# Forget gates in two planes, their sum by a transfer, and the order of a row's work on ScalarE, TensorE and VectorE

## The edit

The forget gate of a row is stored as two planes of 64 channels instead of one tile of 128. ScalarE writes the first plane a second time, into the sum tile, and a GpSimd transfer adds the second plane to it; the GpSimd addition is gone, and a coefficient that shared the sum tile has one of its own. ScalarE's gates are split into units 0 to 2, 3 to 5 and 6 to 11, with the squares between them. TensorE adds the Gram matrix of a row at the start of the row after, its sums for inp alternate with its transposes, and four gate units stand ahead of the sums for fah. VectorE does the first half of the a products before inp 2 and 3.

```diff
--- before.py
+++ after.py
@@ -26,7 +26,7 @@
 ALL = "all"
 CHAIN = [(name, part) for names, parts in (
     (["b_straight"], [ALL]), (["b_cross"], [ALL]), (["softplus"], [0, 1]), (["gain"], [0, 1]),
-    (["inp"], [0, 1]), (["inp"], [2, 3]), (["a_straight", "a_cross"], [0]), (["a_straight", "a_cross"], [1]),
+    (["inp"], [0, 1]), (["a_straight", "a_cross"], [0]), (["inp"], [2, 3]), (["a_straight", "a_cross"], [1]),
     (["trace2"], [ALL]), (["fah"], [0, 1]), (["e1"], [ALL]), (["trace4"], [ALL]), (["e2"], [ALL]), (["n4"], [ALL]), (["fah"], [2, 3]),
     (["b4"], [ALL]), (["k2", "b4e2", "dk2", "b2"], [ALL]), (["n2"], [ALL]), (["k1", "b2e1", "dk1", "b1"], [ALL]),
     (["matrix_part"], [0, 1]), (["scalar_part"], [0, 1]),
@@ -86,7 +86,7 @@
             X = [sb(f"x_row{i}", [P, NB, C]) for i in range(3)]
             XN = sb("xn", [P, NB, C])
             XNT = sb("xn_t", [P, NB, P])
-            FGS = [sb(f"forget{i}", [P, NB, C]) for i in range(2)]
+            FGS = [sb(f"forget{i}", [P, 2, NB, H]) for i in range(2)]
             IG = sb("in_gate", [P, NB, C])
             SP = sb("soft", [P, NB, C])
             RL = sb("soft_relu", [P, NB, C])
@@ -97,7 +97,8 @@
             FSUM, FPROD, TR1, DT1, HS1, DT2, TR2, TR4, HS2, DT4, HS4, NN = [
                 sb(n, [P, NB, H]) for n in ("forget_sum", "forget_prod", "trace1", "det1", "half1", "det2", "trace2",
                                             "trace4", "half2", "det4", "half4", "n_coef")]
-            KK, K1, AC = DT4, FSUM, TR4
+            KK, AC = DT4, TR4
+            K1 = sb("k1_coef", [P, NB, H])
             stats1 = sb("stats_x", [P, NB, 6])
             stats2 = sb("stats_x1", [P, NB, 6])
             moment = [[sb(f"{n}{i}", [P, NB]) for n in ("mean_dif", "square_sum", "mean_sum", "dif_sq", "var_half", "var")] for i in (1, 2)]
@@ -141,6 +142,7 @@
             norm1_ready = sem("norm1_ready")
             norm2_ready = sem("norm2_ready")
             forget_prod = sem("forget_prod")
+            forget_half = sem("forget_half")
             forget_sum = sem("forget_sum")
             traces = sem("traces")
             coef_step = sem("coef_step")
@@ -304,12 +306,12 @@
                                 if src is not KK:
                                     last.then_inc(n_sums, 1)
 
-                    def add_gram(half):
-
-                        pe.wait_ge(lnx_ready, 2 * (r - 1) + half + 1)
-                        for b in range(half * HB, (half + 1) * HB):
+                    def add_gram(nth, last_one=False):
+
+                        pe.wait_ge(lnx_ready, 2 * nth)
+                        for b in range(NB):
                             last = nc.tensor.matmul(psM[:, 0:C + 1], LNX[:, b, 0:C], LNX[:, b, 0:C + 1], start=False,
-                                                    stop=fixed(r) and r == ROWS and b == NB - 1)
+                                                    stop=last_one and b == NB - 1)
                         last.then_inc(gram_added, 1)
 
                     def gates(first, end):
@@ -326,9 +328,12 @@
                                                         start=True, stop=True)
                             last.then_inc(gate_sums, 1)
 
+                    if from_row(r, 2):
+                        add_gram(r - 1)
                     if has_chain(r):
                         bx(0)
-                        bx(1)
+                        if not has_next(r):
+                            bx(1)
                     if has_next(r):
                         for g in range(NGRP):
                             pe.wait_ge(xn_ready, NGRP * (r + 1) + g + 1)
@@ -339,27 +344,24 @@
                             for b in range(4):
                                 last = nc.tensor.transpose(psT[:, b, :], XN[:, 4 * g + b, :], ident[:, :])
                             last.then_inc(xn_turned, 1)
-                            if g == 2 and has_chain(r):
-                                bx(2)
-                                bx(3)
+                            if g < 3 and has_chain(r):
+                                bx(g + 1)
                     elif has_chain(r):
                         bx(2)
                         bx(3)
-                    gates(0, 3)
+                    gates(0, 4)
                     if has_chain(r):
                         ah(0)
                         ah(1)
-                    gates(3, 4)
+                    gates(4, 6)
                     if has_chain(r):
                         ah(2)
-                    if has_chain(r):
                         ah(3)
-                    if has_last(r):
-                        add_gram(0)
-                        add_gram(1)
-                    gates(4, UNITS)
+                    gates(6, UNITS)
                     if has_chain(r):
                         n1()
+                    if fixed(r) and r == ROWS:
+                        add_gram(ROWS, last_one=True)
 
                 rows(pe, row)
 
@@ -374,16 +376,22 @@
                     def cf(k):
                         return q[:, k, :].unsqueeze(1).broadcast_to([P, NB, H])
 
-                    def forget_pair(dst, op, done):
+                    def forget_prods():
                         if not has_chain(r):
                             return
                         pool.wait_ge(gate_read, UNITS * (r + 1))
                         if from_row(r, 1):
                             pool.wait_ge(traces, 2 * r)
                             pool.wait_ge(chain, chain_at(r - 1, "scalar_part", 1))
-                        if dst is FSUM and from_row(r, 1):
-                            pool.wait_ge(n_sums, 2 * r)
-                        TT(dst[:, :, :], FG[:, :, 0:H], FG[:, :, H:C], op).then_inc(done, 1)
+                        TT(FPROD[:, :, :], FG[:, 0, :, :], FG[:, 1, :, :], ALU.mult).then_inc(forget_prod, 1)
+
+                    def forget_sums():
+                        if not has_next(r):
+                            return
+                        pool.wait_ge(forget_half, NGRP * (r + 2))
+                        pool.wait_ge(gate_read, UNITS * (r + 2) - 2)
+                        pool.sem_inc(pool_step, 1)
+                        nc.gpsimd.dma_start(FSUM[:, :, :], FGS[(m + 1) % 2][:, 1, :, :], accum_op=ALU.add).then_inc(forget_sum, 16)
 
                     if has_last(r):
                         x_last = x_of(m, -1)
@@ -392,8 +400,7 @@
                             pool.sem_inc(pool_step, 1)
                             nc.gpsimd.dma_start(x_last[:, h * HB:(h + 1) * HB, :], PAS[(m + 1) % 2][:, h * HB:(h + 1) * HB, :],
                                                 accum_op=ALU.add).then_inc(part_added[h], 16)
-                    forget_pair(FPROD, ALU.mult, forget_prod)
-                    forget_pair(FSUM, ALU.add, forget_sum)
+                    forget_prods()
                     if has_last(r):
                         for h in range(2):
                             pool.wait_ge(chain, chain_at(r - 1, "scalar_part", h))
@@ -404,7 +411,7 @@
                     if has_chain(r):
                         pool.wait_ge(coef_ready, r + 1)
                         pool.wait_ge(chain, chain_at(r, "gain", 1))
-                        pool.wait_ge(forget_sum, r + 1)
+                        pool.wait_ge(forget_sum, 16 * (r + 1))
                         TT(TR1[:, :, :], FSUM[:, :, :], cf(0), ALU.mult).then_inc(traces, 1)
                         pool.wait_ge(forget_prod, r + 1)
                         TT(DT1[:, :, :], FPROD[:, :, :], cf(3), ALU.mult).then_inc(traces, 1)
@@ -414,6 +421,7 @@
                             pool.wait_ge(lnx_ready, 2 * (r - 1))
                             pool.wait_ge(norm_stored, 32 * (r - 1))
                         TT(rstd2[:, :], moment[1][5][:, :], minus_half[:, :], ALU.pow).then_inc(root2_ready, 1)
+                    forget_sums()
 
                 rows(pool, row)
 
@@ -443,7 +451,11 @@
                             act.wait_ge(gate_sums, UNITS * (r + 1) + u + 1)
                             sums = psG[:, u % 4, :].rearrange("p (b c) -> p b c", c=C)
                             if k == 0:
-                                nc.scalar.activation(four(FGS[(m + 1) % 2], g), sums, ACT.Sigmoid).then_inc(gate_read, 1)
+                                if g == 0 and from_row(r, 0):
+                                    act.wait_ge(traces, 2 * r + 1)
+                                nc.scalar.activation(four(FSUM, g), sums[:, :, 0:H], ACT.Sigmoid).then_inc(forget_half, 1)
+                                nc.scalar.activation(FGS[(m + 1) % 2][:, :, 4 * g:4 * g + 4, :].rearrange("p k b c -> p b k c"),
+                                                     sums.rearrange("p b (k c) -> p b k c", k=2), ACT.Sigmoid).then_inc(gate_read, 1)
                             elif k == 1:
                                 nc.scalar.activation(four(IG, g), sums, ACT.Sigmoid).then_inc(gate_read, 1)
                             else:
@@ -528,19 +540,22 @@
```

(31 more changed lines are left out.)

## The program it belongs to

```python
x_r, x_i: halves of the normalised input; forget gate f, input gate i, delta d (all from x @ W + b)
forget_gate = sigmoid(x_ri @ Wf + bf + 2.0)          # fg_r, fg_i: its two halves of 64 channels
input_gate  = sigmoid(x_ri @ Wi + bi)
delta       = softplus(x_ri @ Wd + bd) * 0.1
Bx_r, Bx_i  = Br*x_r - Bi*x_i, Br*x_i + Bi*x_r       # spectral coefficients of this row of the image
inp_r, inp_i = delta_r*input_gate_r*Bx_r, delta_i*input_gate_i*Bx_i
def step(h_r, h_i):                                  # 16 steps, h starts at 0
    return fg_r*(Ar*h_r - Ai*h_i) + inp_r, fg_i*(Ar*h_i + Ai*h_r) + inp_i
x = x + (h_r, h_i)                                   # then a layer norm per token, and a recurrent
t = t + ffn(layernorm(t))                            # ffn: y = sigmoid(batchnorm(W t) + V y), over 16384 tokens
```

## Baseline

| | before |
|---|---|
| time, median of 3 runs | 9108.88 us (9104.12 to 9110.72) |
| profiled execution, time | 9110.45 us |
| profiled execution, span | 9108.2 us |
| VectorE (DVE) busy | 7453.1 us, 82% |
| TensorE (PE) matmul busy | 6361.5 us, 70% |
| ScalarE (ACT) busy | 5824.4 us, 64% |
| GpSimd (POOL) busy | 2125.5 us, 23% |
| mean granted TensorE clock | 0.866 |

### Profiler output for the unedited kernel

How to read it: one execution, slowest core, us unless ns; L and a number is a source line. 1 busy time by engine, 2 the same in 40 slices (tenths; PEclk the granted TensorE clock), 3 DMA queues, 4 the chain that set the end, 5 groups by cost and what they waited for, 6 DMA issues and landing times. The chain is left out here.

```text
span 9108.2 us, 120049 instructions
## 1 busy us (share of the span) xinstructions
PE 6361.5 (70%) x32270; PEld 4552.2 (50%) x32270; DVE 7453.1 (82%) x14951; ACT 5824.4 (64%) x11508; POOL 2125.5 (23%) x1157
## 2 busy tenths in 40 slices
PE   6666666666666666666666666666666666999998
PEld 4444444444444444444444444444444444888887
DVE  7888888888888888888888888888888885666664
ACT  6666666666666666666666666666666664555554
POOL 2222222222222222222222222222222221000000
PEclk8888888888888888888888888888888887999999
DMA  2233333322333323333332233333323333888887
GB/s 69 69 73 74 71 76 76 71 71 71 72 75 76 76 68 73 73 71 76 76 72 71 71 74 73 76 76 70 73 71 71 76 76 85 199 197 200 200 196 163
DMA packets 975066, 830.66 MB, mean 91 GB/s; under 512 B 76368, under 2 KB 892496, under 8 KB 958032
## 3 DMA queue, kind: packets, MB, share of 16 engines
q1 hardware_dynamic: 900688, 554.81, 22.6%
q0 software_dynamic: 73728, 268.47, 15.6%
HBM read 284.13 MB, written 270.53 MB: 61 GB/s over the span
## 5 line engine op out<-in xcount | busy, mean ns | idle before, releaser
L270 PE MATMUL ps_add<-prod_a,ident 128*128 128x512 f32 x2048 | 1272.9, 708 | 1869.8 <-DVE prod_b L694 1763.6
L270 PEld LDWEIGHTS ps_add<-prod_a,ident 128*128 128x128 f32 x2048 | 405.3, 220 | 2273.4 <-DVE prod_b L694 1731.3
L325 PEld LDWEIGHTS ps_gate<-gate_w,xn_t 128*128 128x128 f32 x12288 | 1483.1, 200 | 62.3 <-issue 62.3
L325 PE MATMUL ps_gate<-gate_w,xn_t 128*128 128x128 f32 x12288 | 1496.3, 282 | 0.7 <-ACT forget L446 0.7
L270 PE MATMUL ps_add<-prod_b,ident 128*128 128x512 f32 x2048 | 1170.6, 656 | 0.0
L484 ACT ACTIVATE xn<-x_row,nmr_x,rstd_x 128x128 f32<-128x128 f32 x2048 | 827.3, 482 | 211.9 <-DVE prod_b L694 211.9
L311 PE MATMUL ps_gram<-ln_x 128*128 128x129 f32 x4096 | 610.9, 310 | 485.4 <-ACT ln_x L492 485.4
L393 POOL DMA_DIRECT2D x_row<-prod_a x256 | 228.4, 894 | 2990.0 <-DVE prod_a L780 2958.9
L311 PEld LDWEIGHTS ps_gram<-ln_x 128*128 128x128 f32 x4096 | 553.0, 216 | 615.9 <-ACT ln_x L492 615.9
L492 ACT ACTIVATE ln_x<-x_row,nmr_x,rstd_x 128x128 f32<-128x128 f32 x2048 | 812.2, 479 | 17.6 <-DVE nmr_x L650 17.6
L1122 ACT ACTIVATE y_t<-ps_z,vec 128x256 f32<-128x256 f32 x1056 | 500.4, 474 | 456.8 <-PE ps_z L1056 456.8
(11 more groups left out here) (150 smaller groups left out, 14328.1 us busy)
## 6 DMA issues: line engine op xcount, KB each, us to landing
x_block<-x_dram SPq DMA_DIRECT2D x264, 512.0 KB, 5.8
x_row<-in_x_dram SPq DMA_DIRECT2D x256, 512.0 KB, 5.3
x_row<-prod_a POOLq DMA_DIRECT2D x256, 512.0 KB, 4.9
x_row<-inp_vec POOLq DMA_DIRECT2D x256, 512.0 KB, 5.8
x_dram<-x_row SPq DMA_DIRECT2D x128, 1024.0 KB, 3.9
out_dram<-out_half SPq DMA_DIRECT2D x1024, 128.0 KB, 3.1
dft_row<-in_dft_dram SPq DMA_DIRECT2D x128, 64.0 KB, 5.1
norm_block<-norm_dram SPq DMA_DIRECT2D x132, 16.0 KB, 3.9
```

The lines of the kernel that those rows point to most:

```text
L270: last = nc.tensor.matmul(psA[bank][:, :, :], ident[:, :], four(t, g), start=t is terms[0], stop=t is terms[-1])
L325: last = nc.tensor.matmul(psG[:, u % 4, b * C:(b + 1) * C], XNT[:, 4 * g + b, :], wg[:, k * C:(k + 1) * C], start=True, stop=True)
```

## Timing with the edit

Faster: a run takes 11.2% less time than it did.

The changed kernel takes 8092.28 us (median of 3 runs, 8090.40 to 8093.56) against 9108.88 us before: a ratio of 0.8885, 95% interval 0.8865 to 0.8905. That is 1016.6 us less, or 8.0 us for each of some 127 rows. The prediction was 8410 us, with a range of 8340 to 8580 us: the direction was right, and the gain was larger than the whole range allowed.

A forecast was written before the change was run, and what follows sets the result against it. VectorE was taken to set the row phase's pace, 51.29 of 58.70 us busy. Gains of 4.4 + 1.3 = 5.7 us a row over 127 rows, some 720 us, less a little for new waits, gave 8410 us, range 8340 to 8580.

The forecast's parts named there:

- The wait ahead of the last product: At the end of a row, VectorE's 4.4 us wait for ScalarE, in about every row, would go.
- The prediction's copy near 3044.3 us: In the row shown, gates end near 3040 and ScalarE's coefficient copy comes near 3044.3, before VectorE finishes its matrix products.
- The wait for the inp and ah sums: Half of VectorE's a products fill the inp wait, gaining 2.9 us; first fah waits about 1.5 us; net 1.3 us.
- The sum taken from GpSimd: GpSimd loses a 2.33 us sum; the replacing transfer starts long before its reader; no gain entered the total.
- ScalarE's copies and the transfer: ScalarE gets four half-width copies, some 1.4 us, off the path; GpSimd's transfer starts long before its reader.
- The route to a slower kernel that the prediction named: ScalarE's gates ahead of squares delay VectorE some 3 us a row, copies and transfer add 3: 9150 us; slower 0.03.

## Looking back

### Why the prediction was right in direction and too small

The prediction was that the changed kernel would take 8410 us, some 700 us less than before, from 5.7 us a row. It takes 8092.28 us against 9108.88 us, 8.0 us a row less. VectorE sets the pace of the row phase, and the main cause of the gain is that its two waits a row are nearly gone: 3.84 us for ScalarE's last copy and 3.75 us for TensorE's sums ahead of the products inp before, 0 and 0.27 us after, with one new wait of 0.80 us for the sums ahead of the products fah. These 6.5 us are joined by 1.2 us in which VectorE was held by GpSimd, and 0.25 us of gaps at the row's start.

**The wait ahead of the last product: right in its cause, 0.6 us too large.** The prediction said that the gates ending late, behind the Gram matmuls and behind ScalarE's normalisation ln, made VectorE wait 4.4 us, and that the changed order would remove it. 4.4 us is the longest of these waits; the mean was 3.84 us, and it is gone. The two halves of that change are each needed: with ScalarE's gates put back in one run behind ln the kernel took 8676.15 us, and VectorE waited 4.1 us a row for the copy; with only the Gram matmuls put back ahead of the later gates it took 8591.48 us, VectorE waited 3.5 us a row for the copy, and ScalarE stood waiting for a gate sum, 5.49 us in the row read. Each alone brings back about the whole wait, and the gap at the row's start grows to 0.7 us a row in both. So the costs of the parts don't add up: put back one at a time, the sum on GpSimd, the gates, the Gram matmuls and the inp orders cost 169, 584, 499 and 404 us, 1656 us in all, against the 1017 us that the change gained. The prediction's copy near 3044.3 us also stands 4.3 us behind its end of the gates near 3040 us; in the kernel before and in the changed one the copy starts 3.2 us behind that end. No term of the sum hangs on this.

**The wait for the inp and ah sums: mis-sized, 1.3 us instead of 2.7 us a row.** The ah sums are those ahead of the products fah. The step took the inp wait as 2.9 us from one row, where the mean over many rows is 3.75 us, which its own total of 377.8 us over 101 rows gives too; it let the first ah sum come 1.5 us late, and measured is 0.80 us, ahead of the second. It also assumed that the inp wait would go entirely, and 0.27 us stay. Its own 2.9 less 1.5 us is 1.4 us, not 1.3 us. With both orders put back the kernel took 8496.17 us, 3.2 us a row more. And the prediction named VectorE's order as what fills the wait. The runs show another part in front: VectorE's order put back alone cost 84 us and left the inp wait at 0.88 us a row; TensorE's alternation of the sums with its transposes, put back on top of it, cost 320 us more and brought the wait to 3.06 us. With TensorE's old order the sum for inp 2 starts 10.4 us behind the first sum of the row, after three rounds of transposes, the last of which waits 1.38 us for ScalarE's copy; in the alternating order it starts 7.0 us behind it.

**The sum taken from GpSimd: the step that failed.** The prediction said that GpSimd loses a 2.33 us sum, and gave this no value on VectorE's path. In the kernel before, a mean_dif of 16 elements on VectorE took 1.65 us in one row and ended within 0.06 us of GpSimd's sum. With the sum alone put back on GpSimd the kernel took 8261.27 us, 169 us or 1.33 us a row more, and mean_dif took 888 ns in the mean instead of 180 ns. In the sum of the prediction this term was put at nothing; it is 1.2 us a row. What the runs show is an exclusion: a VectorE instruction that reads two operands from SBUF doesn't run together with one of GpSimd's 128x1024 sums or products. The Trainium skill states the rule on the page "SBUF — State Buffer", section "Who interferes with whom": a VectorE instruction with two SBUF inputs contends with a GpSimd instruction that reads SBUF, and one with at most one SBUF input, outside the two-port modes, does not. By that, the sum would cost VectorE up to its own length each time; the traces agree on both counts, with 1.65 us against 0.17 us for a two-input operation and unchanged statistics (one input) beside the same sum.

**ScalarE's copies and the transfer: right.** They were said to lie off the path, ScalarE's four copies a row of the first plane of the forget gate and the transfer that adds the second. ScalarE's busy time rose by 86 us in all, the transfer takes 5.4 us from issue to landing and its reader starts over 20 us after it was issued (3000 to 3021.68), and VectorE's list of waits has neither.

The route to a slower kernel that the prediction named, gates holding up the squares that VectorE needs, did not show: VectorE has no wait for a ScalarE square. The range, 8340 to 8580 us, was too narrow: two terms of over a microsecond a row, one of them not in the sum at all, lay on the same side. Against the 5.7 us a row of the sum, the first wait gave 0.6 us less, the sums 1.4 us more, GpSimd's hold on VectorE 1.1 us more (1.2 us less the 0.14 us by which the small product mag grew) and the gaps 0.25 us more: 7.8 us of the 8.0 us measured.

What stays open: VectorE's new order with TensorE's put back alone was not run, so the 320 us are TensorE's share only with VectorE's order as before. Nor were ScalarE's gates and the Gram matmuls put back together, so how the end of the row behaves with both is argued from the single runs. Why the gap booked as "issue" at the row's start grows where the row's end is late wasn't tried either. It comes in about one row of six, and six rows are one turn of the kernel's loop. Its longest is 0.6 us in the changed kernel and 4.9 us with the gates put back, where it makes 64.1 us in 90 rows.

### What to carry to other kernels

Look for VectorE instructions whose time is far above that of their twins of the same size: a hold by GpSimd is booked as busy time and is in no list of waits, so an engine that looks 82% busy may have less to do than that. Take the length of a repeated wait from its total over many rows, divided by the rows, and not from the row on the screen. When several waits of one chain are removed together, each part put back alone can cost more than its share; price them by the slack that is left in the kernel with all of them, here 0.5 and 1.0 us in two rows.

### What the runs showed of the hardware

The exclusion works both ways, and the start of an instruction doesn't say when it got to work. It was seen with GpSimd's sums and products of 128x1024 elements. GpSimd's power of 128x16 elements, 3.91 us from 3030.74 us on in the changed kernel, did not hold up the two-operand products that VectorE began at 3030.63 and 3031.77 us: they took 1.22 and 1.24 us. With the forget sum placed on GpSimd beside VectorE's unbroken run of two-operand instructions, GpSimd's 2.33 us instruction was shown as 7.44 us in the mean: in one row it began at 3044.20, VectorE's instructions ran on at their usual 1.22 us up to 3049.51, and it ended 2.2 us behind VectorE's pause there for a result of its own; VectorE's next two then took 4.40 instead of 2.36 us. The same page of the Trainium skill, "SBUF — State Buffer", section "Who interferes with whom", says that issue order and not the shape of an operation decides who blocks. The trace agrees with both outcomes, and shows that in a back-to-back run VectorE kept its turn from one instruction to the next; for the power of 128x16 elements, which reads SBUF too, it shows no hold. That placement cost 235 us over the changed kernel, the one at the start of the row 169 us, and the transfer in its place shows in none of VectorE's waits.
